# Projected tiles move to the second gap of a unit, turned heads to the third

**Trace summary.** How to read it: one execution, slowest core, us unless ns; L and a number is a source line. 1 busy time by engine, 2 the same in 40 slices (tenths; PEclk the granted TensorE clock), 3 DMA queues, 4 the chain that set the end, 5 groups by cost and what they waited for, 6 DMA issues and landing times.

```text
span 2359.1 us, 64991 instructions
## 1 busy us (share of the span) xinstructions
PE 2297.3 (97%) x19670; PEld 1321.2 (56%) x19670; DVE 2070.3 (88%) x9178; ACT 1789.1 (76%) x3456; POOL 1558.7 (66%) x2471
## 2 busy tenths in 40 slices
PE   6999999999999999999999999999999999999997
PEld 4555555555555555555555555555555555555454
DVE  5889999999999999999999899999999999999655
ACT  3577778887877788778777877877778778777753
POOL 4467766666767666776776667776666777776442
PEclk9899999999999999999999999999999999999999
DMA  7555555555555555556555556555565556555111
GB/s 120 91 88 107 105 97 102 103 99 110 107 106 106 95 108 101 98 108 116 104 97 100 102 99 112 106 109 103 97 111 97 98 110 114 105 97 91 57 50 58
DMA packets 171909, 235.09 MB, mean 100 GB/s; under 512 B 26280, under 2 KB 87344, under 8 KB 171568
## 3 DMA queue, kind: packets, MB, share of 16 engines
q1 hardware_dynamic: 170608, 229.37, 53.0%
q10 hardware_dynamic: 960, 1.57, 0.5%
HBM read 58.34 MB, written 17.30 MB: 32 GB/s over the span
## 4 chain that ended last, share of the span: by engine, by line
PE 86%; ACT 5%; issue 2%; POOL 2%; DMA 2%; DVE 1%; SPq 1%; ACTq 0%; POOLq 0%; DVEq 0%
PE out_t L675 26%; PE score_t L714 23%; PE misc L779 13%; PE score L725 9%; PE out_t L753 6%; PE misc L809 5%; ACT heads_t L596 4%; PE score L867 2%; PE misc L746 2%; SPq L385 1%; DMA stack_q<-neg_l 1%; PE score L883 1%; PE misc L792 1%; DMA stack_q<-part_l 1%; POOL prob L456 0%
## 5 line engine op out<-in xcount | busy, mean ns | idle before, releaser
L931 DVE CUSTOM_DVE_ANT_0 junk<-score,mask_rows 128x384 bf16<-128x384 f32 (+3 forms) x3584 | 1681.8, 516 | 197.4 <-PE score L725 190.4
L570 ACT ACTIVATE prob<-score_t 128x512 f32<-128x512 f32 x2560 | 1359.7, 597 | 229.8 <-PE score_t L714 225.4
L456 POOL TENSOR_SCALAR_AFFINE_SELECT prob<-prob 128x512 f32<-128x512 f32 (+1 forms) x1280 | 713.1, 562 | 600.4 <-ACT prob L570 552.3
L714 PE MATMUL score_t<-stack_q,stack_k 50*128 50x128 f32 (+5 forms) x4096 | 975.3, 358 | 12.1 <-DVE max_cols L931 5.5
L725 PE MATMUL score<-stack_k,stack_q 48*128 48x512 f32 (+3 forms) x4096 | 973.2, 348 | 2.7 <-DMA stack_q<-part_l 1.5
L714 PEld LDWEIGHTS score_t<-stack_q,stack_k 50*128 50x128 f32 (+1 forms) x4096 | 609.0, 186 | 543.9 <-ACT prob L570 304.9
L675 PE MATMUL out_t<-prob,value 128*17 128x512 f32 (+3 forms) x8192 | 657.0, 439 | 0.0
L725 PEld LDWEIGHTS score<-stack_k,stack_q 48*128 48x128 f32 x4096 | 614.5, 188 | 24.8 <-DVE max_cols L931 9.4
L931 DVE DVE_READ_ACCUMULATOR2_ANT max_cols<- 128x1 f32 x4096 | 341.2, 83 | 0.0
L675 PEld LDWEIGHTS out_t<-prob,value 128*17 128x17 f32 x8192 | 184.7, 97 | 210.5 <-issue 128.0
L486 POOL TENSOR_TENSOR part_l<-part_f,part_h 128x512 fp32r<-128x512 f32 x192 | 245.6, 1279 | 16.3
(11 more groups left out here) (99 smaller groups left out, 1731.4 us busy)
## 6 DMA issues: line engine op xcount, KB each, us to landing
stack_k<-part_h SPq DMA_DIRECT2D x512, 128.0 KB, 4.3
stack_k<-part_l SPq DMA_DIRECT2D x256, 128.0 KB, 5.2
stack_q<-part_h SPq DMA_DIRECT2D x248, 128.0 KB, 4.1
x_full<-x_turned SPq DMA_DIRECT2D x32, 512.0 KB, 13.7
x_in<-L_attn_x SPq DMA_DIRECT2D x32, 512.0 KB, 5.3
layer_out<-x_in SPq DMA_DIRECT2D x32, 512.0 KB, 5.4
stack_q<-part_l SPq DMA_DIRECT2D x124, 128.0 KB, 5.1
x_next<-L_attn_x SPq DMA_DIRECT2D x32, 384.0 KB
```

Source lines behind the costliest of these rows:

```text
L456: e.affine_select(out=view, in_=view, compare_op=ALU.is_ge, fill=0.0, base=-unit_parts(unit)[1], pattern=[[0, runs], [0, cut], [1, P]], ch ...
L570: e.activation(prob[pair % RING][:, slot % 2 * 512:slot % 2 * 512 + 512], score_t[time % KEY_DEPTH][:, :], ACT.Exp, scale=1.0 / np.sqrt(HE ...
L714: done = e.matmul(score_t[now % KEY_DEPTH][:, col:col + n], keys[rows, pair, kb * P:(kb + 1) * P], stack_q[b % 2][rows, pair, kb * P:token ...
L931: e.tensor_tensor_reduce(junk[count % JUNK][:, 0:n], score[number % MAX_DEPTH][:, col:col + n], mask, 1.0, -3e38, ALU.add, ALU.max, max_co ...
```

**Timings so far.**

| | us |
|---|---|
| median of 3 runs (2355.31 to 2364.48) | 2360.48 |
| the profiled execution, its time | 2360.84 |
| the profiled execution, its span | 2359.1 |
| TensorE busy in the span | 2297.3 (97%) |
| VectorE busy | 2070.3 (88%) |
| ScalarE busy | 1789.1 (76%) |
| GpSimd busy | 1558.7 (66%) |

**Reference program.**

```python
def _L0_attn_ref(x, W_attn, b_attn, W_k2, b_k2, W_proj, b_proj):
    qk = x @ W_attn + b_attn
    q, k = (qk[..., :C], qk[..., C:])
    ...
    v = x.reshape(B, T, H, d).transpose(0, 2, 1, 3)
    y = _causal_attn(q, k, v)
    e = v[:, :, 1:, :] - y[:, :, :-1, :]
    k2 = (x[:, :-1] @ W_k2 + b_k2).reshape(B, T - 1, H, d).transpose(0, 2, 1, 3)
    q2 = q[:, :, 1:, :]
    y2 = _causal_attn(q2, k2, e)
    y2 = jnp.concatenate([jnp.zeros_like(y2[:, :, :1, :]), y2], axis=2)
    ...
    return proj(y) + proj(y2)
...
x = _layernorm(x + _L0_attn_ref(x, ...), axis=-1)
x = _layernorm(x + _L0_ffn_ref(x, ...), axis=-1)   # routed FFN, 8 experts, 512 tokens
```

**Modification.** The pieces move from slot 7 to slot 4, and the turning and output projection of y, now in slot 4 too, write out_t in place of misc. The turning of the heads moves from slot 4 to slot 7 and writes misc in place of out_t. VectorE normalises the turned heads in slot 1 of the following unit rather than in slot 4, adds the residual and takes the statistics in slot 4, and GpSimd takes the normalised heads up in slot 4 rather than slot 0. ScalarE copies the turned maxima ahead of the head sums. The waits follow the two banks' new users. The table of the last batch changes likewise.

```diff
-PIECES = {(7, 7): ("k", 0, 0), (0, 7): ("q", 0, 1), (1, 7): ("k", 1, 2), (2, 7): ("q", 1, 3),
-          (4, 7): ("k2", 0, 4), (5, 7): ("k2", 1, 5)}
+PIECES = {(7, 4): ("k", 0, 0), (0, 4): ("q", 0, 1), (1, 4): ("k", 1, 2), (2, 4): ("q", 1, 3),
+          (4, 4): ("k2", 0, 4), (5, 4): ("k2", 1, 5)}
...
-USUAL = {"proj": ((3, 7), (6, 7)), "added": ((4, 0), (7, 0)), "stats": ((5, 5), (6, 4), (7, 5), (8, 1)),
-         "var": ((8, 3),), "guess": ((8, 4),), "refine": ((8, 5),), "apply": ((8, 8), (11, 5), (12, 4), (13, 2)), "store": ((13, 4),)}
-LAST = {"proj": ((3, 7), (4, 7)), "added": ((3, 9), (4, 9)), "stats": ((4, 1), (4, 3), (5, 1), (5, 2)),
-        "var": ((5, 3),), "guess": ((5, 4),), "refine": ((5, 5),), "apply": ((5, 7), (5, 8), (5, 9), (6, 0)), "store": ((6, 1),)}
+USUAL = {"proj": ((3, 4), (6, 4)), "added": ((3, 4), (6, 4)), "stats": ((4, 4), (5, 4), (7, 4), (8, 4)),
+         "var": ((8, 5),), "guess": ((8, 6),), "refine": ((8, 7),), "apply": ((11, 3), (11, 4), (12, 3), (13, 3)), "store": ((13, 5),)}
+LAST = {"proj": ((3, 4), (4, 4)), "added": ((3, 6), (4, 6)), "stats": ((3, 8), (3, 9), (4, 8), (4, 9)),
+        "var": ((5, 4),), "guess": ((5, 5),), "refine": ((5, 6),), "apply": ((5, 7), (5, 8), (5, 9), (6, 0)), "store": ((6, 1),)}
...
-                ended = time - 7
+                ended = time - 10
...
-                ended = time - 3
+                ended = time - 6
...
-                if slot == 0 and 0 <= done < end:
+                if slot == 4 and 0 <= done < end:
...
-                ended = time - 7
+                ended = time - 9
...
-                if slot == 2 and 0 <= unit - 1 < end:
-                    e.wait_ge(s_pv, GROUP * unit)
-                    if unit == 1:
-                        e.wait_ge(s_floor, GROUP)
-                    if unit >= 2:
-                        e.wait_ge(s_turned, unit - 1)
-                    e.activation(heads_t[:, :], out_t[:, :], ACT.Identity, bias=sum_floor[:, 0:1]).then_inc(s_heads, 1)
...
+                if slot == 2 and 0 <= unit - 1 < end:
+                    e.wait_ge(s_pv, GROUP * unit)
+                    if unit == 1:
+                        e.wait_ge(s_floor, GROUP)
+                    if unit >= 2:
+                        e.wait_ge(s_turned, unit - 1)
+                    e.activation(heads_t[:, :], out_t[:, :], ACT.Identity, bias=sum_floor[:, 0:1]).then_inc(s_heads, 1)
...
-                        e.activation(y_t[:, hf, :], misc[:, :], ACT.Copy).then_inc(s_yt, 1)
+                        e.activation(y_t[:, hf, :], out_t[:, :], ACT.Copy).then_inc(s_yt, 1)
...
-                b = ahead - 1
-                if 0 <= b < batches:
-                    for hf in range(halves):
-                        if (place, slot) == ((1, 4), (2, 4))[hf]:
-                            e.wait_ge(s_full, min(N_PIECES * (b + 2) + 2 + hf, N_PIECES * batches))
-                            e.wait_ge(s_added, GROUPS * b + GROUPS // halves * (hf + 1))
-                            if hf:
-                                e.wait_ge(s_yt, halves * b + 1)
-                            for t in range(blocks):
-                                done = e.transpose(misc[:, t * P:(t + 1) * P], y_sum[b % 2][:, t, hf * P:(hf + 1) * P], ident[:, :])
-                            done.then_inc(s_yt_pe, 1)
-
-
-                if slot == 4 and 0 <= unit - 1 < end:
-                    e.wait_ge(s_heads, unit)
-                    for t in range(blocks):
-                        done = e.transpose(out_t[:, t * P:(t + 1) * P], heads_t[:, t * P:(t + 1) * P], ident[:, :])
-                    done.then_inc(s_turned, 1)
+                for a, b in ((0, ahead + 1), (1, ahead)):
+                    if (place, slot) == ((7, 2), (3, 2))[a] and 0 <= b < batches:
+                        e.wait_ge(s_max, MAX_BEFORE[SLOTS] * (UNITS * b + GROUPS * (a + 1)))
+                        if unit < 2:
+                            e.wait_ge(s_full, min(N_PIECES * (b + 1) + (4 if a else 0), N_PIECES * batches))
+                        if unit >= 2:
+                            e.wait_ge(s_normal, unit - 1)
+                        e.transpose(misc[0:64, 0:P], max_cols[b % 2][:, a, :, :, :].rearrange("p s h q -> p (s h q)"),
+                                    ident[:, :]).then_inc(s_neg_pe, 1)
 
 
                 piece = piece_ending(place, slot, ahead, batches)
@@ -763,14 +753,10 @@
                         e.wait_ge(s_wsplit, 4)
                     if n:
                         e.wait_ge(s_full, n)
-                    if place == 1 and ahead >= 1:
-                        e.wait_ge(s_yt, halves * ahead - 1)
-                    if place == 2 and ahead >= 1:
-                        e.wait_ge(s_yt, halves * ahead)
-                    if place == 4 and ahead >= 1:
-                        e.wait_ge(s_attended, 2 * ahead - 1)
-                    if place == 7 and ahead + 1 >= 0:
-                        e.wait_ge(s_negl, 2 * ahead + 3)
+                    if unit >= 2:
+                        e.wait_ge(s_normal, unit - 1)
+                    if place == UNITS - 1 and ahead + 1 >= 0:
+                        e.wait_ge(s_negh, 2 * ahead + 3)
                     for c in range(halves):
                         if n % N_PIECES == 0:
                             e.wait_ge(s_xsplit, 2 * (halves * b + c + 1))
@@ -780,17 +766,18 @@
                                             stop=(c == halves - 1 and i == TERMS - 1))
                     done.then_inc(s_piece, 1)
 
-                for a, b in ((0, ahead + 1), (1, ahead)):
-                    if (place, slot) == ((7, 2), (3, 2))[a] and 0 <= b < batches:
-                        e.wait_ge(s_max, MAX_BEFORE[SLOTS] * (UNITS * b + GROUPS * (a + 1)))
-                        e.wait_ge(s_full, min(N_PIECES * (b + 1) + (4 if a else 0), N_PIECES * batches))
-                        if ahead >= 1:
-                            if a:
-                                e.wait_ge(s_yt, halves * ahead)
-                            else:
-                                e.wait_ge(s_attended, 2 * ahead)
-                        e.transpose(misc[0:64, 0:P], max_cols[b % 2][:, a, :, :, :].rearrange("p s h q -> p (s h q)"),
-                                    ident[:, :]).then_inc(s_neg_pe, 1)
+
+                b = ahead - 1
+                if 0 <= b < batches:
+                    for hf in range(halves):
+                        if (place, slot) == ((1, 4), (2, 4))[hf]:
+                            e.wait_ge(s_heads, min(unit, end))
+                            e.wait_ge(s_added, GROUPS * b + GROUPS // halves * (hf + 1))
+                            if hf:
+                                e.wait_ge(s_yt, halves * b + 1)
+                            for t in range(blocks):
+                                done = e.transpose(out_t[:, t * P:(t + 1) * P], y_sum[b % 2][:, t, hf * P:(hf + 1) * P], ident[:, :])
+                            done.then_inc(s_yt_pe, 1)
 
                 now_due = due("proj", time)
                 if now_due:
@@ -798,17 +785,29 @@
                     if b == 0 and pair == 0:
                         e.wait_ge(s_wproj, 32)
                     e.wait_ge(s_yt, halves * (b + 1))
-                    e.wait_ge(s_full, min(N_PIECES * (b + 2) + (6 if pair else 4), N_PIECES * batches))
+                    e.wait_ge(s_heads, min(unit, end))
                     if pair:
                         e.wait_ge(s_attended, 2 * b + 1)
-                    elif b + 1 < batches:
-                        e.wait_ge(s_negl, 2 * b + 4)
                     for j in range(2):
                         t = 2 * pair + j
                         for c in range(halves):
-                            done = e.matmul(misc[:, j * width:(j + 1) * width], y_t[:, c, t * P:(t + 1) * P], wp[:, c, :],
+                            done = e.matmul(out_t[:, j * width:(j + 1) * width], y_t[:, c, t * P:(t + 1) * P], wp[:, c, :],
                                             start=(c == 0), stop=(c == halves - 1))
                     done.then_inc(s_proj, 1)
+
+
+                if slot == 7 and 0 <= unit - 1 < end:
+                    e.wait_ge(s_heads, unit)
+                    made = piece_ending(place, 4, ahead, batches)
+                    if made:
+                        e.wait_ge(s_full, made[3] + 1)
+                    elif place == 3:
+                        e.wait_ge(s_negh, 2 * ahead + 2)
+                    elif unit >= 2:
+                        e.wait_ge(s_normal, unit - 1)
+                    for t in range(blocks):
+                        done = e.transpose(misc[:, t * P:(t + 1) * P], heads_t[:, t * P:(t + 1) * P], ident[:, :])
+                    done.then_inc(s_turned, 1)
 
 
                 if slot == 9 and 0 <= unit < end:
@@ -818,7 +817,11 @@
                     elif g == 0:
                         e.wait_ge(s_value1, b + 1)
                     if unit:
-                        e.wait_ge(s_normal, unit)
```

(24 more changed lines are left out.)

**Estimate beforehand.** TensorE was taken as the bound, VectorE next. Saving 0.33 us in some 187 of 256 units gave 62 us, less 14 us for separated turnings, net 48 us: 2312 us, within 2282 to 2352 us.

**Outcome.** Run time went up by 5.1%.

The changed kernel took 2478.47 us (median of 4 runs, 2478.23 to 2479.32), the kernel before 2357.89 us in the same call: 1.0511 times the time, interval 1.0491 to 1.0531, or 120.6 us more. The profiled execution has a span of 2476.5 us against 2359.1 us.

What follows compares the result with a forecast made beforehand.

Steps and rivals of the forecast that it cites:

- VectorE as second to TensorE with 8% to spare: Whole unit: VectorE, 458.39 us busy in 500, keeps its work, so a unit can't get shorter by more than about 8%.
- or for VectorE's maxima: Last run, after a 0.66 us turn: waits for maxima, 0.4 us in 192 units, 77 us; slower, chance 0.11.
- The exponentials behind the copy of the projected tile: Last run: waits for exponentials held up behind that copy; same 0.4 us in 192 units, 77 us; slower, chance 0.11.
- VectorE's residual add and statistics fall into its own pause: Second gap: VectorE's add and statistics fall into its pause behind the second run; no size given.
- The copy of the head sums and the third run: Second gap and third run: copy hidden, 0.10 us, third run shorter, 0.23 us, in some 187 units: 62 us gained.
- turning y and the heads apart: Turning y and turning heads no longer stand back to back: estimated loss of 0.2 us in 64 units, 14 us.
- The copy's own term: Second gap: ScalarE's copy of out_t hides behind projection that needs no copy, 0.10 us in some 187 units.
- 48 us forecast: Whole kernel: net gain of 48 us, 62 us gained against 14 us lost.

**Why the prediction was wrong.**

The prediction was 2312 us and faster with 0.8; measured were 2478.47 us against 2357.89 us, 5.1% slower.

**The main cause: VectorE's row maxima hold TensorE's last run of scores.** There are three buffers of plain scores, so slot 9 of a unit's ten can't begin before VectorE has taken the maxima of slot 6. Before, the 1.6 to 2 us of projection stood between the third run (slots 5 to 7) and the last (slots 8 and 9), and VectorE caught up in that time: slot 9 began 0.57 us after the maximum on the average. The change put the projection ahead of the third run, into the second gap (behind slot 4), where VectorE has run out of scores (it stood 0.64 us in one unit looked at closely), and left 0.66 us of turning behind it. Slots 5 to 7 cost VectorE 0.71 us each; now slot 9 begins 0.15 us after the maximum of slot 6 in all 184 units looked at, and slot 2 of the next unit, late in its turn, 0.15 us after that of slot 9 in 99% of them. That made the last run 3.13 us and the first run (slots 0 to 2) 1.04 us longer in each batch of eight units. With 256 of the 384 columns left out of one maximum in each of slots 5 to 7, 0.26 us a slot, the changed kernel took 2367.7 us in place of 2478.5; the kernel before, cut in the same way, fell by 9.3 us only, to 2350.4. The distance of 120.6 us shrank to 17.3 us.

**The step that failed: VectorE as second to TensorE with 8% to spare.** The prediction took VectorE's 458.39 us of busy time in 500 us as room for a unit 8% shorter, and its sum put the wait for VectorE's maxima at nothing. The 8% is an average. What counts is whether VectorE's pause can be where its work is. The change moved the pause to the second gap, ahead of the scores that it would have to work on, and a pause there can't be used for them: of the 1.14 us a unit in which VectorE now stands, 0.98 us lie in the second gap and the third run, where 0.13 us lay before, and 0.01 us between slot 7 and the next unit's slot 0. VectorE's share fell to 437.08 us in 500, and it set the pace of the last run nonetheless. The prediction named this as its way to a slower kernel ("or for VectorE's maxima"), with 0.4 us in 192 units and 0.11 as the chance; it is 0.39 us in all 256 units in the last run (3.13 us by eight) and 0.13 us in the first. The 0.4 us was read from no row, so that it came so near is luck.

**The exponentials behind the copy of the projected tile,** the other half of that sentence, cost next to nothing here: with that copy cut from 512 to 128 columns the changed kernel took 2476.1 us, and the exponentials came only 0.08 us earlier. The exponential of slot 6 was ready 0.43 us or more ahead of slot 9 in every unit looked at.

**"VectorE's residual add and statistics fall into its own pause": wrong for the add, at a small price.** The add needs the output projection, which fills the same gap. VectorE waits for it in its program order, 73.0 us in all 64 adds, takes 0.69 us, and only then reaches the maxima of slot 5. Most of this falls into time in which it would have waited for slot 5's scores anyway: the last run takes 1.13 us in the two units with an add, against 1.05 us in the others.

**The copy of the head sums and the third run: right in mechanism, the third run mis-sized.** The two terms were to bring 62 us, 0.10 us for the copy and 0.23 us for the third run in 187 units. The third run did get shorter, by 0.72 us a batch, which is 23 us and not the 43 us that 0.23 us in 187 units make: the difference of 0.30 us behind it was read from one unit (the sixth of a batch), and the mean over units was 0.09 us. The copy is out of the way in units with a piece: with the short maxima the first, fifth and sixth unit took 7.97, 7.99 and 8.00 us, against 8.37, 8.23 and 8.45 us in the kernel before. It isn't in the two units with an output projection, which writes the bank that the copy reads and so still waits: the seventh took 8.50 us there against 8.51 before. The term set against them, turning y and the heads apart, is 13 us by its own factors (0.2 us in 64 units) and not 14; in the two units that turn y the second and third gap together take 3.42 us in both kernels, so it cost nothing that shows. The copy's own term came out in sum: in the first, fifth and sixth unit the two gaps together got 0.18 to 0.22 us shorter, 19 us in 32 batches, as much as 0.10 us in 187 units make.

**Two waits that the prediction didn't see** cost 25.5 us together (45.4 us beside the short maxima); putting ScalarE's copy of the head sums back ahead of the turned maxima in the fourth unit, and spreading the steps of the norm over more slots, brought the changed kernel to 2452.9 us. In the fourth unit the output projection stood behind ScalarE's copies of the turned maxima and, after them, that of the head sums; and the norm's refinement, in slots that follow each other closely, delayed GpSimd's mask for the value product of the second unit. With these two and the short maxima the kernel took 2322.3 us, 28 us less than the kernel before with the same short maxima: more than half of the 48 us forecast is in the change, and the three waits hid it. No run shows it with the maxima whole. Part of the rest shows in the trace of that kernel: from the value product to slot 3 the fourth and eighth units, where the maxima are turned, took 1.90 and 2.01 us, against 1.65 us in both before. In the fourth the turning of the maxima begins 0.15 us after VectorE has normalised the heads, which the change put into slot 1; in the eighth the last part of the value product starts 0.35 us late, 0.05 us after GpSimd's mask of the last pair of slots. Together that is 0.61 us a batch, about 20 us; no run took these waits away.

The Trainium skill, "Trainium Kernel Development and Optimization", Best Practices, says that matmul busy time is a bad measure of how near a kernel is to its limit and that the busy share of the weight loads is better. The traces agree: matmul busy time fell from 496.44 to 485.42 us in 500 (2.2%), weight loads from 287.06 to 274.47 us (4.4%), and the matmuls done fell by 5.4%. The Trainium skill, "Perfetto Trace Analysis", Optimization Strategy, says that the same gap repeating on the engine that should be full can mean too few buffers for the next tile. This trace fits it: in every unit slot 9 begins 0.26 us or more later behind slot 8 than before, waiting for one of three score buffers; no run here had a fourth.

**What to carry to other kernels.**

Where one engine feeds another through a few buffers, filler work belongs behind the run whose consumer is slow, so that the consumer catches up while the producer does something else; ahead of the run it gives the consumer a pause that it can't use. Before moving filler between gaps, take each run's time on the consumer (here 0.71 us a slot) and count from the run's first tile to the first buffer that is needed again; an engine's share of busy time doesn't answer that. And test what the chain of waits names as the releaser: shorten it alone, and see whether the time moves.

**What the runs showed of the hardware.**

TensorE's wait for VectorE ended some time after the maximum itself: the first matmul of slot 9 never began less than 0.15 us after the end of VectorE's read-out, in the changed kernel and with ScalarE's copy of the projected tile cut short alike, while in the kernel before slots 2, 6 and 7 began as little as 0.05 us after the end of the exponential that they need. The wait also cost more than its own length: slot 9 began 0.29 us later behind slot 8 on the average, and the time from slot 9 to the value product was 0.43 us in the changed kernel against 0.33 us before, the matmuls being the same. Together that is the 0.39 us by which the last run grew; with the short maxima the second part is 0.33 us again.
